# Two-layer graph network on one core: b4 added per tile by GpSimd, and a second home for the features

**Trace summary.** One profiled execution on the slowest core, in us unless ns is written; L12 is line 12 of the kernel. 1 busy time (PEld: TensorE's weight loads), 2 busy tenths in 40 slices (PEclk: granted clock), 3 DMA queues, 4 the chain that ended last, 5 costly groups with the idle time before them and its releaser, 6 DMA issues.

```text
span 856.7 us, 17084 instructions
## 1 busy us (share of the span) xinstructions
PE 769.2 (90%) x4832; PEld 597.8 (70%) x4832; DVE 498.9 (58%) x1322; ACT 444.4 (52%) x884; POOL 149.2 (17%) x257
## 2 busy tenths in 40 slices
PE   1787999899899969999999924999999999999797
PEld 1563577677677724666566623999999999999685
DVE  6748899899898210211222123575557777777684
ACT  1578898888788310110011112555554766775693
POOL 4400022132132211000007234330004400000300
PEclk9895799999999989999999976999999999999999
DMA  6000011111111123000021333000000100000044
GB/s 191 7 8 7 1 46 46 47 44 44 46 44 49 61 94 112 2 1 0 0 96 51 121 99 129 2 0 0 0 0 1 44 0 1 0 24 1 1 135 122
DMA packets 39888, 35.89 MB, mean 42 GB/s; under 512 B 8617, under 2 KB 37835, under 8 KB 39821
## 3 DMA queue, kind: packets, MB, share of 16 engines
q1 hardware_dynamic: 36630, 31.94, 12.1%
q10 hardware_dynamic: 3190, 3.20, 1.1%
HBM read 22.30 MB, written 12.84 MB: 41 GB/s over the span
## 4 chain that ended last, share of the span: by engine, by line
PE 76%; issue 8%; DVE 6%; POOL 3%; ACT 2%; DMA 2%; ACTq 1%; SPq 1%; DVEq 1%; POOLq 0%
PE ps L1339 32%; PE ps L1159 14%; PE ps L1165 11%; PE ps L1239 5%; PE ps L1389 5%; PE ps L1283 4%; PE ps L1136 2%; ACT counts L654 2%; DVE oh_key L921 1%; DMA feat_dram<-hl 1%; PE ps L1189 1%; DVE ln_st L824 1%; POOL ln_tmp L505 1%; ACTq L647 1%; PE ps L1242 1%
## 5 line engine op out<-in xcount | busy, mean ns | idle before, releaser
L1339 PE MATMUL ps<-act_hi,weights_in_counts 128*128 128x448 f32 x672 | 210.5, 367 | 28.3 <-issue 28.3
L654 ACT ACTIVATE counts<-ps 128x350 f32 x392 | 164.4, 489 | 29.4 <-PE ps L1242 18.3
L1165 PE MATMUL ps<-feat,counts 128*128 128x256 f16 x1250 | 169.4, 273 | 1.5 <-issue 1.0
L1339 PEld LDWEIGHTS ps<-act_hi,weights_in_counts 128*128 128x128 f32 x672 | 127.4, 190 | 38.9 <-issue 28.6
L1159 PE MATMUL ps<-counts,feat 128*128 (+1 forms) x700 | 136.3, 355 | 7.7 <-DMA feat<-feat_dram 7.7
L1165 PEld LDWEIGHTS ps<-feat,counts 128*128 (+1 forms) x1250 | 106.1, 97 | 30.9 <-issue 11.2
L723 ACT ACTIVATE e_buf<-counts,bn_shift,bn_scale 128x448 f32 (+1 forms) x112 | 84.8, 757 | 78.6 <-POOL bn_shift L555 41.1
L1239 PE MATMUL ps<-oh_key,oh_b 128*128 128x350 f16 x392 | 105.1, 336 | 14.5 <-ACT counts L654 7.2
L1159 PEld LDWEIGHTS ps<-counts,feat 128*128 128x128 f16 x700 | 67.8, 98 | 71.8 <-issue 9.6
L715 ACT ACTIVATE counts<-ps,bias 128x448 f32 x28 | 17.7, 635 | 154.3 <-PE ps L1283 154.3
L921 DVE TENSOR_SCALAR oh_key<-iota_key,t_key 128x350 f16<-128x350 f16 x392 | 95.3, 307 | 0.0
(11 more groups left out here) (151 smaller groups left out, 925.8 us busy)
## 6 DMA issues: line engine op xcount, KB each, us to landing
weights_in_counts_<-in_L_gnn_W_dram SPq DMA_DIRECT2D x2, 2048.0 KB, 8.1
counts<-in_x_dram ACTq DMA_DIRECT2D x4, 768.0 KB, 7.3
xt<-in_x_dram SPq DMA_DIRECT2D x24, 128.0 KB
x_dram<-xt SPq DMA_DIRECT2D x24, 128.0 KB, 1.7
feat_dram<-hl SPq DMA_DIRECT2D x24, 128.0 KB, 1.7
w<-x_dram SPq DMA_DIRECT2D x6, 512.0 KB, 3.8
x_dram<-w SPq DMA_DIRECT2D x6, 512.0 KB, 2.8
feat<-feat_dram SPq DMA_DIRECT2D x3, 768.0 KB, 6.5
```

What stands on the lines that cost most here:

```text
L654: act.activation(counts[:, :, bass.ds(first, WIN)], ps[t % BANKS][:, 0:KEYS].rearrange("p (a w) -> p a w", w=WIN), ACT.Copy).then_inc(wind ...
L1165: ins = pe.matmul(ps[6 + b][0:w, 0:D], flat_counts[:, bass.ds(s * AW + tile * P, w)], feat[:, s, part * D:(part + 1) * D], start=(s == 0 a ...
L1339: ins = pe.matmul(ps[bank + m][:, 0:DW], wt[l][:, k, cols], a[:, slot, :], start=(start and n == 0), stop=(stop and n == 2))
```

**Timings so far.**

| what | before |
|---|---|
| median of 3 runs | 859.12 us (858.66 to 860.56) |
| profiled execution, its own time | 858.47 us |
| its span in the trace | 856.7 us |
| mean granted TensorE clock | 0.955 |
| busy: TensorE, VectorE, ScalarE, GpSimd | 769.2, 498.9, 444.4, 149.2 us |
| TensorE busy from 498 to 526 us, granted clock there | 0.07 us, 0.59 |
| granted clock from 526 to 545 us, and from 545 to 650 us | 0.88, 1.00 |

**Task.**

```python
def norm(x):                       # layernorm, then relu
    m, v = x.mean(-1, keepdims=True), x.var(-1, keepdims=True)
    return maximum((x - m) / sqrt(v + 1e-5), 0)
def bn_elu(h, g, beta):            # batch norm over the 3125 nodes, then elu
    return elu(g * (h - h.mean(0)) * rsqrt(h.var(0) + 1e-5) + beta)

h = norm(x)
x = x + relu((segment_sum(h[src], dst) + h) @ W0)          # first layer; x is called x1 from here on
h = norm(x)
a = (1 + eps) * h + segment_sum(h[src], dst)               # second layer
a = bn_elu(a @ W1 + b1, g1, beta1)                         # 256 -> 512
a = bn_elu(a @ W2 + b2, g2, beta2)                         # 512 -> 1024
a = bn_elu(a @ W3 + b3, g3, beta3)                         # 1024 -> 512
out = x + a @ W4 + b4                                      # 512 -> 256
```

**Modification.** b4 is added to each x1 tile in the first layer, in place, by GpSimd after ScalarE has read the tile; the later pass over x1 in DRAM is dropped. The second layer's features go to a tensor of their own, `feat1`, that lies over the tables of the build (and over the start of `feat`); its pieces are loaded at several points, two of them by ScalarE while the last gathers run, and the last tile's features are written into it directly. The last two tiles are gathered one after the other. The first chunk's two halves f run side by side, piece by piece.

```diff
-    PIECES = [(0, 6), (6, 12), (13, 19), (19, 24), (24, 25), (12, 13)]
+    X_TILE = 17
+    PAD_X = 336
+    PIECES = [(0, 10), (13, X_TILE), (X_TILE + 3, FULL), (10, 12), (FULL, NT), (12, 13), (X_TILE, X_TILE + 3)]
...
             def store(n, tile, b, rows=P):
-                wait_apart(sp, x1_done, n + 2)
+                wait_apart(sp, x1b_done, n + 1)
                 sp.dma_start(x1_dram[bass.ds(tile * P, rows), :], xt[0:rows, b, :]).then_inc(x1_out, 16)
...
-                if n == NT - 2:
-                    sp.wait_ge(feat_out, 16 * (NT - 1))
-                    for g, (a, b) in enumerate(PIECES[:4]):
-                        sp.wait_ge(piece_free, g + 1)
-                        sp.dma_start(feat[:, a:b, :], tiled["feat"][:, a:b, :]).then_inc(feat_in[g], 16)
-                store_feat(n, place(n), rows)
-                if n >= NT - 2:
-                    g = 4 + n - (NT - 2)
-                    sp.wait_ge(feat_out, 16 * (n + 2))
-                    sp.wait_ge(agg[0], NT)
-                    sp.dma_start(feat[0:rows, place(n), :], feat_dram[place(n) * P:place(n) * P + rows, :]).then_inc(feat_in[g], 16)
-
-            sp.wait_ge(built, 1)
-            sp.wait_ge(self_ready, 1)
+                if n < NT - 1:
+                    store_feat(n, place(n), rows)
+
+            sp.wait_ge(agg[0], NT)
+            sp.wait_ge(feat_out, 16 * NT)
+            for g in (2, 3):
+                a, b = PIECES[g]
+                sp.dma_start(feat1[:, a:b, :], tiled["feat"][:, a:b, :]).then_inc(feat_in[g], 16)
+            sp.dma_start(feat1[0:TW, FULL, :], feat_dram[FULL * P:FULL * P + TW, :]).then_inc(feat_in[4], 16)
             sp.dma_start(w1[:, :, :], W1.rearrange("(k p) n -> p k n", p=P)).then_inc(w1_in, 16)
+            sp.wait_ge(x1_out, 16 * NT)
+            a, b = PIECES[6]
+            sp.dma_start(feat1[:, a:b, :], tiled["feat"][:, a:b, :]).then_inc(feat_in[6], 16)
...
-            with sp.Fori(0, FULL // QT) as c:
-                sp.dma_start(xb[:, :, :], tiled["x1"][:, bass.ds(c * QT, QT), :]).then_inc(xb_in, 16)
-                wait_apart(sp, xb_done, c + 1)
-                sp.dma_start(tiled["x1"][:, bass.ds(c * QT, QT), :], xb[:, :, :]).then_inc(xb_out, 16)
-                wait_apart(sp, xb_out, 16 * c + 16)
...
                 pool.tensor_tensor(ln_tmp[0:p, 3, b:b + 1], ln_tmp[0:p, 1, b:b + 1], ln_tmp[0:p, 2, b:b + 1], ALU.mult).then_inc(l0_norm, 1)
+                wait_apart(pool, h0, n + 1)
+                pool.tensor_tensor(xt[0:p, b, :], xt[0:p, b, :], b4row[0:p, :], ALU.add).then_inc(x1b_done, 1)
...
-            with pool.Fori(0, FULL // QT) as c:
-                add_b4(c, QT, P)
-            add_b4(FULL // QT, 1, TW)
...
                 high(n)
+                if n == STEPS - LEAD:
+                    act.wait_ge(built, 1)
+                    for g in range(2):
+                        a, b = PIECES[g]
+                        act.dma_start(feat1[:, a:b, :], tiled["feat"][:, a:b, :]).then_inc(feat_in[g], 16)
...
-                if first:
-                    for g, (a, e) in enumerate(PIECES):
+                for s in range(NT):
+                    add_source(f, s, c * DW, DW)
+                add_own_scaled(f, j, b).then_inc(agg[1], 1)
+
+            def first_aggregate1():
+
+                for g, (a, e) in enumerate(PIECES):
+                    if g == 5:
+                        pe.wait_ge(lo0, NT + 1)
+                    else:
                         pe.wait_ge(feat_in[g], 16)
+                    if g == 4:
+                        pe.wait_ge(tail_clear, 2)
+                    for f in (1, 0):
+                        if g == 0:
+                            pe.wait_ge(u_out[1], 1 + f)
+                            pe.wait_ge(r_out, NT + 2 - f)
                         for s in range(a, e):
-                            add_source(f, s, c * DW, DW)
...
+                            add_source(f, s, 0, DW)
+                for f in range(2):
+                    add_own_scaled(f, 0, 0).then_inc(agg[1], 1)
...
-            for n in range(STEPS - LEAD + 1, NT - 2):
-                gather_all(n, place(n), n % 2)
-            pe.wait_ge(r_out, NT)
-            for g, (a, e) in enumerate(PIECES):
-                for s in range(a, e):
-                    gather(FULL, (NT - 2) % 2, s, TW)
-                    ins = gather(SEAM_TILE, (NT - 1) % 2, s)
-                if g < 4:
-                    ins.then_inc(piece_free, 1)
-            gather_own(FULL, (NT - 2) % 2, TW).then_inc(agg[0], 1)
-            gather_own(SEAM_TILE, (NT - 1) % 2).then_inc(agg[0], 1)
+            for n in range(STEPS - LEAD + 1, NT):
+                gather_all(n, place(n), n % 2, TW if place(n) == FULL else P)
...
-            pe.wait_ge(r_out, NT + 2)
-            aggregate1(0, 0, 0, first=True)
-            aggregate1(1, 0, 0)
+            first_aggregate1()
             pe.wait_ge(w1_lo_ready, 1)
```

More of the change, by code:

```diff
@@ L134, in gnn_two_layer_program @@
         counts = sb(graph, "counts", [P, NT, AW], f16)
-        feat = sb(graph, "feat", [P, NT, 2 * D], f16)
         build = ExitStack()
@@ L145, in gnn_two_layer_program @@
         t_b = sb(build, "t_b", [P, TILES], f32)
-        t_a16 = sb(build, "t_a16", [P, TILES], f32)
-        t_dst = sb(build, "t_dst", [P, TILES], f32)
         diag = sb(build, "diag", [P, P], f32)
@@ L151, in gnn_two_layer_program @@
         seam = sb(build, "seam", [P, NT, WIN], f16)
+        sb(build, "pad_to_x", [P, PAD_X], f16)
+        t_a16 = sb(build, "t_a16", [P, TILES], f32)
+        t_dst = sb(build, "t_dst", [P, TILES], f32)
+        feat = sb(build, "feat", [P, NT, 2 * D], f16)
         build.close()
+        moved = ExitStack()
+        feat1 = sb(moved, "feat1", [P, NT, 2 * D], f16)
+        w1_hi = sb(moved, "w1_hi", [P, DK, H1], f32r)
+        w1_lo = sb(moved, "w1_lo", [P, DK, H1], f32r)
+        u_lo = sb(moved, "u_lo", [P, DK, DW], f32r)
+        u_hi = sb(moved, "u_hi", [P, DK, DW], f32r)
+        moved.close()
         after_tables = ExitStack()
-        sb(after_tables, "build_part", [P, sum(-(-n // 16) * 16 for n in (KEYS, P, NT, RING * KEYS, RING * P, RING * NT, 2 * TILES, 2 * TILES))], f16)
+        sb(after_tables, "feat1_before_x", [P, X_TILE, 2 * D], f16)
         xt = sb(after_tables, "xt", [P, 2, D], f32)
@@ L157, in gnn_two_layer_program @@
         after_tables.close()
[L158 to L170, removed]
+        raw1 = ExitStack()
+        sb(raw1, "feat1_", [P, NT, 2 * D], f16)
+        sb(raw1, "w1_hi_", [P, DK, H1], f32)
+        w1 = sb(raw1, "w1", [P, DK, H1], f32)
+        raw1.close()
         graph.close()
@@ L277, in gnn_two_layer_program @@
         h0, hi0, lo0, x1_out, feat_out = (sem(n) for n in ("h0", "hi0", "lo0", "x1_out", "feat_out"))
-        tail_clear, piece_free = sem("tail_clear"), sem("piece_free")
+        tail_clear = sem("tail_clear")
         feat_in = [sem(f"feat_in{g}") for g in range(len(PIECES))]
-        xb_in, xb_done, xb_out = sem("xb_in"), sem("xb_done"), sem("xb_out")
+        x1b_done = sem("x1b_done")
         w1_in, w2_in, w3_in, w4_in = sem("w1_in"), sem("w2_in"), sem("w3_in"), sem("w4_in")
@@ L310, in wait_apart, with last_hl @@
             eng.sem_inc(waits_apart, 1)
+        def last_hl(n, p):
+            return feat1[:, SEAM_TILE, :] if n is NT - 1 else hl[0:p, :]
         def place(n):
@@ L402, in _ @@
             sp.dma_start(w1[:, :, :], W1.rearrange("(k p) n -> p k n", p=P)).then_inc(w1_in, 16)
+            sp.wait_ge(x1_out, 16 * NT)
+            a, b = PIECES[6]
+            sp.dma_start(feat1[:, a:b, :], tiled["feat"][:, a:b, :]).then_inc(feat_in[6], 16)
             sp.wait_ge(agg[1], 2 * W2_CHUNKS)
             sp.dma_start(raw_w[2], W2.rearrange("(k p) n -> p k n", p=P)).then_inc(w2_in, 16)
-            sp.wait_ge(w1_lo_ready, 1)
-            sp.wait_ge(x1_out, 16 * NT)
-            with sp.Fori(0, FULL // QT) as c:
-                sp.dma_start(xb[:, :, :], tiled["x1"][:, bass.ds(c * QT, QT), :]).then_inc(xb_in, 16)
-                wait_apart(sp, xb_done, c + 1)
-                sp.dma_start(tiled["x1"][:, bass.ds(c * QT, QT), :], xb[:, :, :]).then_inc(xb_out, 16)
-                wait_apart(sp, xb_out, 16 * c + 16)
@@ L414, in _ @@
-            sp.dma_start(xb[0:TW, 0, :], x1_dram[FULL * P:FULL * P + TW, :]).then_inc(xb_in, 16)
-            sp.wait_ge(xb_done, FULL // QT + 1)
-            sp.dma_start(x1_dram[FULL * P:FULL * P + TW, :], xb[0:TW, 0, :]).then_inc(xb_out, 16)
             sp.wait_ge(agg[1], 2 * (DC + 1))
             sp.dma_start(raw_w[3], W3.rearrange("(k p) n -> p k n", p=P)).then_inc(w3_in, 16)
-            sp.wait_ge(xb_out, 16 * (NT // QT + 1))
             sp.sem_inc(o_sent[0], 16)
@@ L516, in _ @@
             pool.wait_ge(w1_in, 16)
-            pool.wait_ge(x1_out, 16 * NT)
-            pool.wait_ge(lo0, NT + 1)
             pool.tensor_copy(w1_hi[:, :, :], w1[:, :, :]).then_inc(w1_hi_ready, 1)
             pool.wait_ge(w1_hi_ready, 1)
```

(44 more changed lines are left out.)

**After the run.** Change in run time: -3.9%.

The kernel after takes 825.38 us (median of 4 runs, 824.50 to 826.48) against 859.14 us before: a ratio of 0.9609, 95% interval 0.9592 to 0.9626, or 33.8 us less. The profiled execution took 825.51 us, and its span is 823.7 us against 856.7 us.

A forecast was written before the change was run, and what follows sets the result against it. TensorE was taken to bound the kernel, idling in two stretches that the change shortens. From 859 us: 14 less between the layers, 23 at the layer boundary, 1 for the clock, plus 2 for the loop, giving 823 us, range 815 to 833.

The forecast's parts named there:

- about 23 us: At the boundary before layer 2: without the b4 additions statistics start near 498, TensorE resumes near 503.5, about 23 us less.
- 2 x 5.7 us: Between the layers: the last two tiles' gathers take 2 x 5.7 us from 295.2, ending about 306.7.
- The step that failed: Between the layers: remaining loads begin near 312, after the last tile's x1 store, and land before their pieces are reached.
- the stretch: From the last gathers to the second layer's second chunk, which then starts near 328: 14 us less.
- The forecast's own case against it: First layer's loop: about 20 additions each hold VectorE's one-hots or x1 store and loads over 2 us; 40 us; slower 0.03.
- The charge for the loop: First layer's loop: a 128x256 addition per tile on GpSimd, about 0.6 us alone, slowed beside VectorE; 2 us charged in all.
- The microsecond for the clock: Behind the gap at the layer boundary: perhaps 1 us less of half-rate TensorE clock.

**Why the prediction was right.**

**The main cause of the gain is that GpSimd no longer has a pass over x1 ahead of the batch norm in its program.** Before, seven rounds of loading x1, adding b4 and storing it ran until 520.8 us, while TensorE had finished the product with W1 at 498.07 us and idled 28.28 us. With that pass alone taken out of the kernel before (b4 left out), the kernel took 836.28 us against 858.66, and the gap was 6.05 us. In the changed kernel, which took 825.38 us in all, it is 6.03 us. The forecast said about 23 us here, from the 2 us that GpSimd needs from the statistics to the first bn_shift and 3.5 us more to the first matmul; measured were 22.3 us. The step was right because it followed one engine's program order: the page calls the gap "issue", time in which TensorE waited for nothing that the profile shows, and only GpSimd's timeline tells what held it up.

**The gathers of the last two tiles.** The forecast took 2 x 5.7 us for them, one by one, from the row of a single tile, and their end near 306.7 us; they end near 306. With this order alone, the loads begun behind it, the kernel before took 851.58 us, 7.1 us less, and the second chunk came 8.0 us sooner after the end of the loop in which `counts` is built; with the whole change it came 9.5 us sooner. Interleaved, two matmuls with weight loads of 64 columns alternated with two of 128 columns, and 100 took 16.58 us; 50 of either width by themselves take 5.6 us. The Trainium skill, TensorEngine Tiling (Array Packing), Key Properties, says that changing the tiling mode, not just the tile, drains TensorE. The trace agrees as far as it goes: 0.166 us for each matmul when the widths alternate, 0.112 us when they don't; its rows name the loads 128*64 and 128*128, and what happens inside the array they don't show.

**The step that failed** is "The remaining loads begin only when the last tile's x1 is stored, near 312, and should land before their pieces are reached", so that the stretch would give 14 us. It gave 9.5, or 10.5 with the microsecond by which the loop ended earlier. The loads were issued from 315.63 us, TensorE stood from 317.6 to 320.08, and the 44 matmuls behind the wait took 9.96 us, where the same 44 take 8.49 with no wait ahead of them, in a run of the kernel after without the early loads: the granted clock was 0.50 from 320 to 322 and 0.73 to 324 us. What the forecast left out is that 1792 KB of early loads run beside the small stores on which the last tiles depend. A store of 128 KB took 2.37 us ahead of them and 4.24 on the chain beside them; a feature store kept ScalarE waiting until 8.2 us after its issue, where without the early loads ScalarE went on 2.8 us after the issue of the same store and waited for none. Without them the kernel took 821.28 us, the remaining loads were issued at 311.51 us, near the forecast's 312, and the second chunk started at 327.04 instead of 332.16. The other half of the cause is the addition itself: x1 is stored only behind the layernorm, and SyncE issues the feature store after it. Without the additions, x1 stored as soon as VectorE has made it, and with the early loads in place, the kernel took 822.08 us, and the second chunk started at 327.33. The forecast's own case against it named this path, the x1 store and the loads behind it, but for 20 tiles and 40 us; it came about at the last tiles only, and cost about 5 us. The Trainium skill, DMA: Bandwidth & Descriptors, Issuing engines are not separate DMA queues, says that DMAs started by ScalarE and SyncE run on the same engines and interleave. The trace agrees: ScalarE's loads moved the DMA share to 0.77 from 291 to 299 us, against 0.20 in the run without them, and SyncE's stores got slower.

**The charge for the loop.** The forecast charged 2 us in all for the additions in the loop in which `counts` is built and the tiles are gathered; measured was nothing. It took an addition at about 0.6 us alone; alone it takes 0.73 us, as the last addition of the kernel before did (0.72), and in the loop 1.22 us. There the additions lengthen VectorE's one-hots from 307 to 323 ns, or by 5.3 us from 100 to 280 us, but the loop takes 171.93 us with them and 171.95 without. VectorE's extra work went into waits that it had anyway: its idle time for TensorE, ahead of the one-hots' operand `oh_b`, fell from 9.7 us before to 6.0, and that for ScalarE, ahead of `hl`, from 4.4 to 1.8.

**The microsecond for the clock.** The forecast hoped for 1 us less of TensorE's lower clock behind the shorter gap. From the first product with W2 to the end the kernel takes 329.87 us instead of 330.35, so it was 0.5 us at most; the granted clock was 0.50 in the first 4 us behind the gap before (526 to 530 us), and now 0.50 from 494 to 496 us and 0.71 to 498. That 825.4 us came so near to 823 is in part luck: some 4 us too much were forecast at the gathers and 1.5 us too much at the boundary and for the clock, and the charge of 2 us for the loop, which didn't come, made up for part of it.

**What to carry to other kernels.**

Where an engine off the critical path has a long, latency-bound chore ahead of a short step that everything waits for, the chore's end sets the time, however small the engine's busy share (17% here): look at that engine's timeline at every gap that the page leaves unexplained. A load that is started early for the next stage is not free when the present stage sends small results through DRAM on its chain: leave slack for it, and issue those small stores ahead of anything that waits for a longer path (which no run here tried in itself). Interleaving matmuls with weight loads of different widths can cost more than it hides; time one tile of each by itself first.

**What the runs showed of the hardware.**

- Alternating weight loads 64 and 128 columns wide cost half again as much: 16.58 us for 100 matmuls of 256 columns, against 5.58 and 5.56 us for the same 100 in two blocks of 50. The interleaved ones also write to two PSUM buffers in turn, but that alone is not slow here: the one-hot matmuls of the loop change their buffer each time, and 350 and 25 columns take 0.15 and 0.02 us.
- GpSimd's additions slowed VectorE a little: a one-hot of 350 f16 values took 323 ns with them and 307 without. GpSimd's addition of 256 f32 values took 1221 ns in the loop beside the one-hots and 730 in the tail without them; that VectorE is the reason was not tested by itself.
- The moment at which TensorE's clock rose to its upper level near the start of the loop differed between runs whose code is the same up to there: the mean granted clock from 95 to 100 us was 0.79 in the profile before and 0.61 in the one without the pass, and the first gather behind the loop started at 283.89 and 285.21 us. The microsecond that the kernel after has ahead there is of that size, and no run shows that the change has a part in it.
